# Row maxima between the key quarters: TensorE products replaced by GpSimd copies, GpSimd's context splits placed by round

## The chip, the cores and the metric

The kernel runs on the 8 NeuronCores of one Trainium2 chip. Each core takes 4 of the 32 batch elements and runs the same program; the cores don't talk to each other. The metric is device time in microseconds of the slowest core.

## The reference

One layer of a perceiver-like model on x (32 x 64 x 256): cross attention to a long context with a bias, a gated causal attention over 64 tokens, and a mixture of 8 experts. The part that is touched is the cross attention, cut here to its core:

```python
q = jnp.einsum('bld,dhk->blhk', layernorm(x), wq) + bq     # 64 queries, 16 heads of 16
k = jnp.einsum('bld,dhk->blhk', ctx, wk) + bk               # ctx: 1601 keys of 256
v = jnp.einsum('bld,dhk->blhk', ctx, wv) + bv
logits = jnp.einsum('bqhd,bkhd->bhqk', q / 4, k) + bias      # bias (1, 16, 64, 1601)
attn = jax.nn.softmax(logits, axis=-1)
out = jnp.einsum('bhqk,bkhd->bqhd', attn, v) @ wo + bo
```

## The kernel before

The cross attention of a core runs in 32 rounds (`NROUND`): 4 batch elements (called batches here, `b`), 8 rounds each (`ROUNDS`, round `s` of a batch). A round handles 32 queries of 8 heads (4 row groups of 32 rows, `NR`). The 128 partitions of a score bank are four quarters of 32 partitions (`QS_PARTS`, `QR`): quarter a holds the same 32 queries against a quarter of the keys. So VectorE's running maximum `top` (128 partitions x 4) is a maximum over one quarter only, and the four quarters of a query stand 32 partitions apart.

A round R on each engine, in the order in which it is written out by hand:

- TensorE (`step`, L410): `turn_tops(R)` transposes `top` into PSUM (L365); `score(R+1)` (L357) fills the four score banks; `spread_tops(R)` writes the negated row maximum back to all four quarters by four small products (L370); every fourth round `fold_heads` (L399, L402); then the projections of the context that `events_at(R)` lists (L320), and in rounds 1 and 2 of every four a half of `weigh` (L388). `score(R+1)` and `turn_tops(R)` wait until VectorE has read all of round R's logits.
- VectorE (`step`, L590): four `logits` (L557: score + bias, with the maximum), the first half of the transpose of the round before (`turn`, L572), `largest(R)` (L564: maximum over the quarters, negated), the second half, and in some rounds the scaling of heads.
- ScalarE: `keep_spread(R)` copies the spread maxima to `neg_max` (L490), then two exponentials (L496), the first eviction of a projection, two exponentials, and the other evictions (L474 keys, L481 values). In round 4 of a batch (`HIGH_AT`) it also casts the second half of the next batch's context (`context_high`, L463).
- GpSimd does little: for batch 1, 2, 3 in turn, as data arrive, the high parts of the first half of the context (`context_high`, L299), and the low parts of all four pieces (`context_low`, L293); it has no part in a round. `high0` and `high1` below are the two casts of the first half, `low0` to `low3` the four subtractions.
- SyncE issues the DMAs of the context; the load of a half waits until TensorE has projected the half before (`p_filled`).

The projections of batch b+1 lie in rounds 4 to 7 of batch b and in rounds 0 to 3 of b+1. Those of the first half wait for `low0` and `low1` (`c_ready`), those of the second for `low2` and `low3`. In the last batch the steps of the gated attention are woven in (`meanwhile`); on GpSimd these ran after all of the cross attention's (two memsets of 128x1024, a root of 128x1, two copies of 128x256).

Of the kernel before, what the change touches and what calls it, by code (L numbers as in the profile page):

```python
# [13 lines left out]
P = 128  # L14
# [132 lines left out]
def cross_attention(nc, dram, sb, bank, sem, keep):  # L147
# [32 lines left out]
    top = [sb(late, f"top{r}", [P, NR]) for r in range(2)]  # L180
    neg_row = [sb(late, f"neg_row{r}", [P, QR]) for r in range(2)]
    neg_max = [sb(late, f"neg_max{r}", [P, NR]) for r in range(2)]
# [6 lines left out]
    score_bank, proj_bank, out_bank, small_bank = bank[0:4], bank[4:6], bank[6], bank[7]  # L189
    folded_at, sums_at, tops_at = slice(P, P + NR * HD), slice(P + NR * HD, P + NR * HD + NR), slice(0, P)  # L190
    spread_at = [slice(P + NR * r, P + NR * (r + 1)) for r in range(2)]
    heads_at = slice(BANK - P, BANK)
# [9 lines left out]
    s_filled, s_read = sem("s_filled"), sem("s_read")  # L202
    tops_turned, neg_ready, neg_spread, neg_kept = sem("tops_turned"), sem("neg_ready"), sem("neg_spread"), sem("neg_kept")
    exp_done, turned = sem("exp_done"), sem("turned")
# [83 lines left out]

    def gpsimd(pool):
        def context_low(b, i):  # L290
            k, cols = PARTS[i]
            pool.wait_ge(c_high[i // KC], KC * b + i % KC + 1)
            nc.gpsimd.tensor_tensor(cT[1][:, k, cols], raw_c[:, k, cols], cT[0][:, k, cols].bitcast(F32),  # L293
                                    ALU.subtract).then_inc(c_ready, 1)

        def context_high(b, i):
# [12 lines left out]
                                bo_x[:, :].rearrange("p (a n) -> p a n", a=1).to_broadcast([P, NT, D]), ALU.add).then_inc(keep.bo_added, 1)  # L309
        for b in range(1, B):  # L310
            for i in range(KC):
                context_high(b, i)
            for i in range(2 * KC):
                context_low(b, i)

    def tensor(pe, meanwhile):
# [43 lines left out]

        def turn_tops(R):
            pe.wait_ge(s_read, NR * (R + 1))
            if R:
                pe.wait_ge(neg_kept, R)
            nc.tensor.matmul(small_bank[0:NR, tops_at], top[R % 2][:, :], ident[:, :], start=True, stop=True).then_inc(tops_turned, 1)  # L365

        def spread_tops(R):
            pe.wait_ge(neg_ready, R + 1)
            for a in range(QS_PARTS):
                last = nc.tensor.matmul(small_bank[a * QR:(a + 1) * QR, spread_at[R % 2]], neg_row[R % 2][0:NR, :],  # L370
                                        ident[0:NR, 0:NR], start=True, stop=True)
            last.then_inc(neg_spread, 1)

        def weigh(n, part):
# [35 lines left out]
        def step(R):  # L410
            n, g = divmod(R, GROUPS)
            turn_tops(R)
            if R + 1 < NROUND:
                score(R + 1)
            spread_tops(R)
            if g == 3 and n:
# [41 lines left out]
    def scalar(act, meanwhile):  # L458
# [28 lines left out]

        def keep_spread(R):
            act.wait_ge(neg_spread, R + 1)
            nc.scalar.copy(neg_max[R % 2][:, :], small_bank[:, spread_at[R % 2]]).then_inc(neg_kept, 1)  # L490
            act.wait_ge(neg_kept, R + 1)
            if R >= TOTALS:
                act.wait_ge(folded, (R - TOTALS) // GROUPS + 1)
# [11 lines left out]
        def step(R):  # L505
            n, g = divmod(R, GROUPS)
            todo = events_at(R)
            if g == 3 and n:
                keep_product(n - 1)
            keep_spread(R)  # L510
            for r in range(NR // 2):
# [38 lines left out]
    def vector(dve, meanwhile):  # L550
# [9 lines left out]
        def largest(R):  # L560
            dve.wait_ge(tops_turned, R + 1)
            if R >= 2:
                dve.wait_ge(neg_spread, R - 1)
            nc.vector.tensor_reduce(neg_row[R % 2][0:NR, :], small_bank[0:NR, tops_at].rearrange("p (a q) -> p q a", a=QS_PARTS),  # L564
                                    AX.X, ALU.max, negate=True).then_inc(neg_ready, 1)
# [77 lines left out]
def gated_attention(nc, dram, sb, bank, sem, keep, cross):  # L643
# [88 lines left out]
    def twice(pool, j):  # L732
# [3 lines left out]
        last.then_inc(twice_ready, 1)  # L736

    def gpsimd(pool):

        pool.wait_ge(*cross["projected"])  # L740

        norm_root(pool, 0)
        zero(pool, 0)
        twice(pool, 0)
# [353 lines left out]

    meanwhile = Phase(meanwhile_sync, None, meanwhile_tensor, meanwhile_scalar, meanwhile_vector)
    return Phase(None, gpsimd, tensor, scalar, vector, {"added": (w_added, NT), "first_tile": (o_filled, KV)}), meanwhile  # L1100
# [368 lines left out]
def build_program(nc, dram, out):  # L1469
    with ExitStack() as ctx:  # L1470
# [135 lines left out]
```

## Time and profile before

| | us |
|---|---|
| Median of 3 runs | 357.66 (355.47 to 358.57) |
| The profiled execution: device time | 358.31 |
| its span on the slowest core (core 6) | 356.4 |
| spans of the 8 cores | 351.8 to 356.4 |
| busy on core 6: TensorE / VectorE / ScalarE / GpSimd | 323.2 / 259.4 / 225.5 / 37.6 |

All rows below are of core 6. Times in rows are microseconds from the start of the span; "x" counts instructions; in brackets stands how long the engine sat idle before an instruction and what it waited for. PE is TensorE, DVE VectorE, ACT ScalarE, POOL GpSimd, SPq the DMA queue of SyncE. Consecutive instructions of one kind overlap, so the price of a step in a row of steps is the distance of the starts, not the duration.

### The profile page before, as it was taken

To read this page: it belongs to the slowest core of one execution; us is meant where nothing else is said; L and a number is where in the kernel's file an instruction comes from. 1 tells how busy PE (TensorE), PEld (TensorE's weight loads), DVE (VectorE), ACT (ScalarE), POOL (GpSimd) and SP (SyncE) were. 2 spreads that over 40 slices of the span, in tenths; PEclk is the share of its full clock that TensorE was granted. 3 is DMA by queue.
4 is the path that set the end of the run, shared out by engine and by line. 5 is a ranking of instruction groups with operands and counts; after the bars stand their busy time and mean duration, and the time that the engine had idled before them with its cause. 6 is when DMAs were issued, how large, how long until landed. Compare 5 with 4: busy or idle time off the path is not lost.

```text
span 356.4 us, 9952 instructions; the slowest of 8 cores (351.8 to 356.4 us)
## 1 busy us (share of the span) xinstructions
PE 323.2 (91%) x4064; PEld 273.9 (77%) x4064; DVE 259.4 (73%) x619; ACT 225.5 (63%) x664; POOL 37.6 (11%) x38
## 2 busy tenths in 40 slices
PE   1659999999999999997598869999999999999997
PEld 0537877776777778784377647888899999999996
DVE  2534888899979998789965556576248879998862
ACT  2525789887978788786553616548444977865460
POOL 1010054050213204000220001000000000000000
PEclk9966999999999999999589969999999999999999
DMA  6991392030302030005616070006037655664000
GB/s 152 313 298 50 84 342 83 4 90 3 99 4 90 2 99 5 2 2 122 247 23 217 2 243 0 0 3 210 28 120 251 189 181 209 235 237 120 0 2 29
DMA packets 21356, 39.08 MB, mean 110 GB/s; under 512 B 2752, under 2 KB 15168, under 8 KB 21184
## 3 DMA queue, kind: packets, MB, share of 16 engines
q1 hardware_dynamic: 20608, 38.19, 33.3%
q8 instruction: 32, 0.52, 0.6%
q10 hardware_dynamic: 704, 0.27, 0.3%
q14 instruction: 12, 0.10, 0.1%
HBM read 38.19 MB, written 0.26 MB: 108 GB/s over the span
## 4 chain that ended last, share of the span: by engine, by line
PE 82%; DVE 8%; issue 3%; DMA 3%; ACT 1%; SPq 1%; POOL 0%; DVEq 0%; ACTq 0%
PE bank L320 20%; PE bank L1332 11%; PE bank L1293 11%; PE bank L388 7%; PE bank L357 6%; PE bank L788 5%; PE bank L853 4%; DMA raw_c<-in_ctxT 3%; DVE probs L557 3%; PE bank L365 2%; PE bank L1275 2%; PE bank L815 2%; DVE PT L572 2%; PE bank L1315 2%; PE bank L370 2%
## 5 line engine op out<-in xcount | busy, mean ns | idle before, releaser
L496 ACT ACTIVATE probs<-probs,neg_max 128x416 f32<-128x416 f32 x128 | 81.0, 634 | 1.0
L557 DVE CUSTOM_DVE_ANT_0 probs<-bank,bias 128x416 f32<-128x416 f32 x128 | 67.8, 585 | 7.0 <-PE bank L357 5.8
L572 DVE STREAM_TRANSPOSE PT<-probs 128x832 f32<-128x832 f32 x64 | 66.2, 1034 | 7.5 <-PE bank L388 6.7
L1373 ACT ACTIVATE h_raw<-bank,b 128x256 f32<-128x256 f32 x56 | 25.1, 534 | 14.9 <-PE bank L1293 14.9
L357 PE MATMUL bank<-KT,QM 32*32 32x416 f32 x1024 | 33.5, 555 | 0.8 <-ACT KT L474 0.8
L1192 DVE TENSOR_TENSOR w_low<-raw_w,w_high 128x2048 fp32r<-128x2048 f32 x14 | 32.0, 2287 | 1.0 <-ACT w_high L1349 0.8
L1293 PE MATMUL bank<-allT_high,w_high 128*128 128x256 f32 x112 | 31.6, 282 | 0.0
L1332 PE MATMUL bank<-w_high,hT_high 128*128 128x256 f32 x112 | 31.5, 281 | 0.0
L1332 PE MATMUL bank<-w_high,hT_low 128*128 128x256 f32 x112 | 31.4, 281 | 0.0
L1332 PE MATMUL bank<-w_low,hT_high 128*128 128x256 f32 x112 | 31.4, 281 | 0.0
L1293 PE MATMUL bank<-allT_high,w_low 128*128 128x256 f32 x112 | 31.4, 280 | 0.0
L1293 PE MATMUL bank<-allT_low,w_high 128*128 128x256 f32 x112 | 31.3, 279 | 0.0
L320 PE MATMUL bank<-wv_high,cT_high 128*128 128x256 f32 (+1 forms) x104 | 30.9, 297 | 0.0
L320 PE MATMUL bank<-wv_high,cT_low 128*128 128x256 f32 (+1 forms) x104 | 29.1, 280 | 0.0
L490 ACT COPY neg_max<-bank 128x4 f32<-128x4 f32 x32 | 5.2, 162 | 37.9 <-PE bank L370 37.7
L320 PE MATMUL bank<-wv_low,cT_high 128*128 128x256 f32 (+1 forms) x104 | 29.1, 280 | 0.0
L320 PE MATMUL bank<-cT_high,wk_high 128*128 128x384 f32 (+2 forms) x64 | 24.7, 386 | 3.6 <-ACT KT L474 1.9
L388 PE MATMUL bank<-PT,V 128*32 128x128 f32 (+1 forms) x832 | 27.3, 284 | 0.3 <-DVE PT L572 0.3
L293 POOL TENSOR_TENSOR cT_low<-raw_c,cT_high 128x768 fp32r<-128x768 f32 (+1 forms) x12 | 22.7, 1917 | 38.0 <-ACT cT_high L463 38.0
L977 ACT ACTIVATE A<-bank,a_neg_top 128x64 f32<-128x64 f32 x64 | 19.2, 330 | 11.2 <-DVE a_neg_top L965 11.2
L1373 ACT ACTIVATE hT_high<-bank,b 128x256 fp32r<-128x256 f32 x56 | 25.5, 549 | 0.0
L370 PEld LDWEIGHTS bank<-ident,neg_row 4*32 4x32 f32 x256 | 10.2, 105 | 19.8 <-DVE neg_row L564 14.4
(148 smaller groups left out, 756.3 us busy)
## 6 DMA issues: line engine op xcount, KB each, us to landing
raw_w<-in_w SPq DMA_DIRECT2D x16, 1024.0 KB, 7.2
bias<-in_bias SPq DMA_DIRECT2D x8, 832.0 KB, 13.8
raw_c<-in_ctxT SPq DMA_DIRECT2D x8, 417.0 KB, 5.0
raw_c<-in_ctxT SPq DMA_DIRECT2D x8, 384.0 KB, 4.9
a_wo<-in_a_wo SPq DMA_DIRECT2D x1, 2048.0 KB, 10.3
a_wq<-in_a_wq SPq DMA_DIRECT2D x1, 1536.0 KB, 12.2
b<-in_b SPq DMA_DIRECT2D x1, 1024.0 KB, 4.7
a_wk<-in_a_wk SPq DMA_DIRECT2D x1, 512.0 KB, 5.3
```

The costliest lines, as they stand in the source:

```text
L293: nc.gpsimd.tensor_tensor(cT[1][:, k, cols], raw_c[:, k, cols], cT[0][:, k, cols].bitcast(F32), ALU.subtract).then_inc(c_ready, 1)
L320: last = nc.tensor.matmul(to, left(k, x), right(k, y), start=(i == 0), stop=(i == len(todo) - 1))
L357: last = nc.tensor.matmul(score_bank[r][a * QR:(a + 1) * QR, 0:ST * QR], QM[rows, c, b, h2, at:at + QR], keys_of(n)[rows, :, a, :], start= ...
L388: last = nc.tensor.matmul(out_bank[r * PR:(r + 1) * PR, 0:P], V[b % 2][0:rows, t, (NR * c + r) * PR:(NR * c + r + 1) * PR], turned_for(n, ...
L496: nc.scalar.activation(probs[R % 2][:, r, :], probs[R % 2][:, r, :], ACT.Exp, bias=neg_max[R % 2][:, r:r + 1], accum_out=total[:, R % TOTA ...
L557: nc.vector.tensor_tensor_reduce(probs[R % 2][:, r, :], score_bank[r][:, 0:ST * QR], bias[:, R % ROUNDS, r, :], 1.0, LOWEST, ALU.add, ALU. ...
L572: nc.vector.transpose(PT[:, slot_of(R) // 2, slot_of(R) % 2, parts, :].rearrange("p r q -> p (r q)"), probs[R % 2][:, parts, :].rearrange( ...
L977: last = nc.scalar.activation(A[r][:, h, :], score_bank[m % 2][:, h * LQ:(h + 1) * LQ], ACT.Exp, bias=neg_top[r][:, h:h + 1], accum_out=to ...
L1192: engine.tensor_tensor(w[1][:, :, :], raws[n][e % 2][:, :, :], w[0][:, :, :].bitcast(F32), ALU.subtract).then_inc(w_low[n], 1)
L1293: last = nc.tensor.matmul(to, left(k, x), right(k, y), start=(i == 0), stop=(i == len(todo) - 1))
L1332: last = nc.tensor.matmul(down_to(e, j), hT[r][x][:, f, j * P:(j + 1) * P], w2[r][y][:, f, :], start=(f == 0 and i == 0), stop=(f == FC - ...
L1373: last = nc.scalar.activation(to[:, half, :], up_bank[q][:, half * TOK:(half + 1) * TOK], ACT.Relu, bias=b1[:, e, 2 * q + half:2 * q + hal ...
```

## The change

The maxima leave TensorE and PSUM. GpSimd copies the four quarters of `top` side by side to partitions 0 to 31 (`move_tops`: four copies of 32x4), VectorE's `largest` reduces that tile in SBUF, and GpSimd copies the result to the four quarters of `neg_max` (`spread_tops`: four more). Each copy waits for the one before it. ScalarE's exponentials wait for the spread alone.

GpSimd thereby takes part in every round, and its splits of the next context get fixed places: `SPLITS` and `FIRST_SPLITS` (the latter for batch 0) name for (round, 0) what runs ahead of that round's moves, and for (round, 1) what runs behind its spread. GpSimd's part of the gated attention moves into the rounds of the last batch (`ZERO_AT`, `ROOT_AT`, `TWICE_AT`).

```diff
+FIRST_SPLITS = {(3, 1): ["high0", "high1", "low0"], (4, 1): ["low1"], (5, 1): ["low2", "low3"]}
+SPLITS = {(0, 1): ["high0", "high1"], (1, 1): ["low0"], (2, 1): ["low1"], (5, 0): ["low2"], (5, 1): ["low3"]}
+ZERO_AT, ROOT_AT, TWICE_AT = (3, 1), (5, 0), (6, 1)
...
-    neg_row = [sb(late, f"neg_row{r}", [P, QR]) for r in range(2)]
+    by_quarter = [sb(late, f"by_quarter{r}", [QR, QS_PARTS, NR]) for r in range(2)]
+    neg_row = [sb(late, f"neg_row{r}", [QR, NR]) for r in range(2)]
...
-        for b in range(1, B):
-            for i in range(KC):
+        def move_tops(R):
+
+            pool.wait_ge(s_read, NR * (R + 1))
+            if R >= 2:
+                pool.wait_ge(neg_ready, R - 1)
+            for a in range(QS_PARTS):
+                if a:
+                    pool.wait_ge(tops_moved, QS_PARTS * R + a)
+                nc.gpsimd.tensor_copy(by_quarter[R % 2][:, a, :], top[R % 2][a * QR:(a + 1) * QR, :]).then_inc(tops_moved, 1)
+
+        def spread_tops(R):
+            pool.wait_ge(neg_ready, R + 1)
+            pool.wait_ge(tops_moved, QS_PARTS * (R + 1))
+            if R >= 2:
+                pool.wait_ge(exp_done, NR * (R - 1))
+            for a in range(QS_PARTS):
+                if a:
+                    pool.wait_ge(neg_spread, QS_PARTS * R + a)
+                nc.gpsimd.tensor_copy(neg_max[R % 2][a * QR:(a + 1) * QR, :], neg_row[R % 2][:, :]).then_inc(neg_spread, 1)
+
+        def split_context(b, what):
+            i = int(what[-1])
+            if what[:-1] == "high":
                 context_high(b, i)
-            for i in range(2 * KC):
+                pool.wait_ge(c_high[i // KC], KC * b + i % KC + 1)
+            else:
                 context_low(b, i)
+                pool.wait_ge(c_ready, 2 * KC * b + i + 1)
+
+        pool.wait_ge(keep.bo_added, 1)
+        for R in range(NROUND):
+            b, s = divmod(R, ROUNDS)
+            splits = {} if b == B - 1 else SPLITS if b else FIRST_SPLITS
+            for what in splits.get((s, 0), []):
+                split_context(b + 1, what)
+            if b == B - 1:
+                meanwhile(pool, s, 0)
+            move_tops(R)
+            spread_tops(R)
+            pool.wait_ge(neg_spread, QS_PARTS * (R + 1))
+            for what in splits.get((s, 1), []):
+                split_context(b + 1, what)
+            if b == B - 1:
+                meanwhile(pool, s, 1)
...
         def step(R):
             n, g = divmod(R, GROUPS)
-            turn_tops(R)
             if R + 1 < NROUND:
                 score(R + 1)
-            spread_tops(R)
...
-        def keep_spread(R):
-            act.wait_ge(neg_spread, R + 1)
-            nc.scalar.copy(neg_max[R % 2][:, :], small_bank[:, spread_at[R % 2]]).then_inc(neg_kept, 1)
-            act.wait_ge(neg_kept, R + 1)
+        def wait_largest(R):
+            act.wait_ge(neg_spread, QS_PARTS * (R + 1))
...
         def largest(R):
-            dve.wait_ge(tops_turned, R + 1)
+            dve.wait_ge(tops_moved, QS_PARTS * (R + 1))
             if R >= 2:
-                dve.wait_ge(neg_spread, R - 1)
-            nc.vector.tensor_reduce(neg_row[R % 2][0:NR, :], small_bank[0:NR, tops_at].rearrange("p (a q) -> p q a", a=QS_PARTS),
+                dve.wait_ge(neg_spread, QS_PARTS * (R - 1))
+            nc.vector.tensor_reduce(neg_row[R % 2][:, :], by_quarter[R % 2][:, :, :].rearrange("q a r -> q r a"),
                                     AX.X, ALU.max, negate=True).then_inc(neg_ready, 1)
...
+    def meanwhile_gpsimd(pool, a, f):
+
+        if (a, f) == ZERO_AT:
+            pool.wait_ge(*cross["projected"])
+            zero(pool, 0)
+            pool.wait_ge(zeroed, 2)
+        if (a, f) == ROOT_AT:
+            norm_root(pool, 0)
+            pool.wait_ge(std_ready, 1)
+        if (a, f) == TWICE_AT:
+            twice(pool, 0)
+            pool.wait_ge(twice_ready, 1)
```

## Rows read from the trace of the kernel before

**Rows 1.** Windows by batch: length, busy us of PE, PEld, DVE, ACT, POOL; clock; DMA.
```profile
24.83:67.92 43.09, 40.50 (x611) 31.91 (x612) 32.92 (x89) 30.73 (x87) 10.46 (x7) 0.90 0.39 129
67.92:106.61 38.69, 37.72 (x705) 29.22 (x704) 34.85 (x95) 31.50 (x93) 9.19 (x6) 1.00 0.15 45
106.61:146.71 40.10, 39.13 (x716) 30.65 (x715) 34.75 (x95) 31.97 (x94) 9.21 (x6) 1.00 0.14 43
146.71:187.97 41.26, 35.25 (x647) 25.77 (x645) 36.00 (x99) 27.25 (x85) 4.93 (x7) 0.88 0.31 92
```
**Rows 2.** Timeline of PE in round 9: start, us, line, tile, count.
```profile
74.86 0.38 PE L365 MATMUL bank<-ident,top 128*4 128x128 f32 x2
75.17 0.98 PE L357 MATMUL bank<-KT,QM 32*32 32x416 f32 x32
75.94 0.40 PE L370 MATMUL bank<-ident,neg_row 4*32 4x4 f32 x8
76.27 0.38 PE L320 MATMUL bank<-wv_high,cT_high 128*128 128x256 f32 x1
...
79.43 0.38 PE L365 MATMUL bank<-ident,top 128*4 128x128 f32 x2
```
**Rows 3.** Timeline of DVE in round 10, from its logits to the next.
```profile
77.03 0.59 DVE L557 CUSTOM_DVE_ANT_0 probs<-bank,bias 128x416 f32<-128x416 f32 x1
...
79.08 0.08 DVE L557 DVE_READ_ACCUMULATOR2_ANT top<- 128x1 f32 x1
...
80.04 0.24 DVE L564 TENSOR_REDUCE neg_row<-bank 4x32 f32<-4x128 f32 x1
80.21 1.02 DVE L572 STREAM_TRANSPOSE PT<-probs 128x832 f32<-128x832 f32 x1
81.26 0.59 DVE L557 CUSTOM_DVE_ANT_0 probs<-bank,bias 128x416 f32<-128x416 f32 x1
```
**Rows 4.** Groups by line and form on POOL: count | busy us, mean ns | idle before.
```profile
L299 POOL CAST cT_high<-raw_c 128x768 fp32r<-128x768 f32 x6 | 5.0, 830 | 46.3 <-DMA raw_c<-in_ctxT 46.2
...
L735 POOL COPY xn_twice<-a_xnT 128x256 f32<-128x256 f32 x4 | 1.5, 398 | 7.8 <-ACT a_xnT L946 7.8
```
**Rows 5.** Timeline of POOL's first memsets, and of a root after DVE.
```profile
0.74 0.10 POOL L301 MEMSET minus_half<- 128x2 f32 x1 [0.29 <-POOLq L1598]
0.90 0.42 POOL L303 MEMSET KT<- 128x384 f32 x1
...
215.64 0.15 DVE L933 TENSOR_SCALAR a_std<-a_mv 128x1 f32<-128x1 f32 x1
215.87 0.55 POOL L938 TENSOR_TENSOR a_std<-a_std,minus_half 128x1 f32<-128x1 f32 x1 [29.89 <-DVE a_std L933]
```
**Rows 6.** Timeline of ACT and POOL from round 12's exponentials to the subtraction.
```profile
90.54 0.65 ACT L496 ACTIVATE probs<-probs,neg_max 128x416 f32<-128x416 f32 x1
...
95.65 1.99 POOL L293 TENSOR_TENSOR cT_low<-raw_c,cT_high 128x834 fp32r<-128x834 f32 x1 [15.19 <-ACT cT_high L463]
```
**Rows 7.** Timeline of the context's DMA issue and POOL's second copy of it.
```profile
71.05 1.75 SPq L258 DMA_DIRECT2D raw_c<-in_ctxT  x2
...
76.02 0.83 POOL L299 CAST cT_high<-raw_c 128x768 fp32r<-128x768 f32 x1 [0.35 <-DMA raw_c<-in_ctxT]
```
**Rows 8.** Timeline of PE: the first projection of batch 1's context.
```profile
51.41 0.45 PE L320 MATMUL bank<-cT_high,wk_high 128*128 128x384 f32 x1
```
**Rows 9.** Windows of 2 us in the last batch, columns as in rows 1.
```profile
166.00:168.00 2.00, 0.39 (x2) 0.00 (x0) 2.00 (x10) 1.95 (x7) 0.00 (x0) 1.00 1.13 254
170.00:172.00 2.00, 0.00 (x0) 0.00 (x0) 1.90 (x9) 2.00 (x7) 0.35 (x1) 0.50 1.07 409
180.00:182.00 2.00, 2.00 (x47) 1.26 (x46) 1.64 (x5) 0.66 (x3) 0.74 (x2) 0.97 0.00 0
```
**Rows 10.** Timeline of PE: turn_tops of rounds 30 and 31.
```profile
179.81 0.52 PE L365 MATMUL bank<-ident,top 128*4 128x128 f32 x2
...
186.76 0.38 PE L365 MATMUL bank<-ident,top 128*4 128x128 f32 x2
```

More of the change, by code:

```diff
@@ L189, in cross_attention @@
     score_bank, proj_bank, out_bank, small_bank = bank[0:4], bank[4:6], bank[6], bank[7]
-    folded_at, sums_at, tops_at = slice(P, P + NR * HD), slice(P + NR * HD, P + NR * HD + NR), slice(0, P)
-    spread_at = [slice(P + NR * r, P + NR * (r + 1)) for r in range(2)]
+    folded_at, sums_at = slice(P, P + NR * HD), slice(P + NR * HD, P + NR * HD + NR)
     heads_at = slice(BANK - P, BANK)
@@ L202, in cross_attention @@
     s_filled, s_read = sem("s_filled"), sem("s_read")
-    tops_turned, neg_ready, neg_spread, neg_kept = sem("tops_turned"), sem("neg_ready"), sem("neg_spread"), sem("neg_kept")
+    tops_moved, neg_ready, neg_spread = sem("tops_moved"), sem("neg_ready"), sem("neg_spread")
     exp_done, turned = sem("exp_done"), sem("turned")
@@ L287, in sync, with gpsimd @@
             meanwhile(sp, b)
-    def gpsimd(pool):
+    def gpsimd(pool, meanwhile):
         def context_low(b, i):
@@ L359, in score @@
                 last.then_inc(s_filled, 1)
[L361 to L372, printed above, removed]
         def weigh(n, part):
@@ L509, in step @@
                 keep_product(n - 1)
-            keep_spread(R)
+            wait_largest(R)
             for r in range(NR // 2):
@@ L736, in twice @@
         last.then_inc(twice_ready, 1)
+    def meanwhile_gpsimd(pool, a, f):
[9 more added lines that the diff above has]
+            pool.wait_ge(twice_ready, 1)
     def gpsimd(pool):
[L740 to L744, printed above, removed]
         pool.wait_ge(*cross["scored"])
@@ L1097, in scalar @@
             meanwhile(act, n)
-    meanwhile = Phase(meanwhile_sync, None, meanwhile_tensor, meanwhile_scalar, meanwhile_vector)
+    meanwhile = Phase(meanwhile_sync, meanwhile_gpsimd, meanwhile_tensor, meanwhile_scalar, meanwhile_vector)
     return Phase(None, gpsimd, tensor, scalar, vector, {"added": (w_added, NT), "first_tile": (o_filled, KV)}), meanwhile
@@ L1519, in _ @@
         def _(pool):
-            cross.gpsimd(pool)
+            cross.gpsimd(pool, meanwhile.gpsimd)
             gated.gpsimd(pool)
```

## Prediction

> **What bounds the kernel now.** I read the cores first, then a table of windows by batch of the cross-attention, then one round on TensorE and one on VectorE, then what GpSimd charges for small work, and last the clock.
>
> A batch is eight rounds. The four windows [rows 1] start at the first logits of rounds 0, 8, 16 and 24; the last ends where TensorE takes up the gate projection (L796), the first work after the last round's small products. Second and third batch: TensorE busy 37.7 of 38.7 us and 39.1 of 40.1, VectorE 34.8, ScalarE 31.5 to 32.0, GpSimd 9.2. So TensorE is first, but VectorE has only 4 us of air per batch.
>
> A TensorE round, by starts [rows 2]: turn_tops 0.31 (74.86 to 75.17), scores 0.77, spread_tops 0.33, projections and weighing to 79.43. The two steps that go away hold 0.64 of 4.57 us.
>
> A VectorE round without a wait [rows 3]: 77.03 to 81.26, 4.23 us: four logits 2.05 (the accumulator that releases the maxima ends 0.08 after the next start), first transpose 0.96 (79.08 to 80.04), reduce 0.17, second transpose 1.05. All 27 rounds from round 4 to 30 can fall to about this and no lower: that is where the relief of TensorE stops.
>
> **What is taken off.** 32 turn_tops and 32 spread_tops, 0.64 each pair: 20.5 us of TensorE work. On ScalarE 32 small copies of neg_max go; they stand where ScalarE waits for the maxima anyway, so I count nothing for them. In the second batch TensorE then needs 38.7 - 8 x 0.64 = 33.6, VectorE 8 x 4.23 plus 0.5 for heads = 34.3. If nothing else changed, the batch would shrink by 4.4. The rest of the working is what eats that.
>
> **Price of a GpSimd step.** No copy of 32x4 is in the trace. Two copies are: 398 ns for 256 elements a partition, 830 ns for 768 [rows 4]. Slope 0.84 ns an element, so 0.18 us is left at none; I take 0.18 for four elements. Each copy waits for the one before: an awaited memset started 0.16 us after the start of the memset it waited for, which took 0.10, so the wait adds 0.06 [rows 5]. A chained step is 0.24. Bounds: below, that memset's 0.16; above, the 0.55 us of a 128x1 power [rows 5] plus 0.06 = 0.61. A copy is nearest to the copies, so 0.24; I keep 0.16 to 0.33 for the range. Entry: VectorE's value ended at 215.79 and GpSimd began at 215.87, 0.08; for the exit, which no row here shows alone, I take half of it, 0.04 [rows 5].
>
> Four copies are 3 x 0.24 + 0.18 = 0.90. From the start of the first transpose: 0.08 + 0.08 + 0.90 + 0.04 = 1.10 until `largest` may run, against the 0.96 which the transpose covers. `largest` now reads 16 elements of SBUF instead of 128 of PSUM; I take 0.15 (0.05 to 0.17). New VectorE round: 2.05 + 1.10 + 0.15 + 1.05 = 4.35, 0.12 over today's free round. Behind the waiting `largest` stand the second transpose and the next logits, and TensorE's next scores wait for those. After `largest`, 0.15 + 0.08 + 0.90 + 0.05 = 1.2 us pass until the exponentials. The second transpose needs the fourth exponential 3.15 later, 4.35 after `largest`; it comes up 4.35 + 0.15 after it, so this just fits.
>
> The Trainium skill has a rule that bears on the 0.18: Perfetto Trace Analysis, section GPSIMD Engine Instruction, calls a GpSimd instruction's span unreliable and wants start-to-start spacing. By that rule the span minus the overlap counts, and the sum would be the 357.7 of the rival whose chain hides; by the span it is the 364.8 below. No pair of chained copies in this trace decides it; each copy here waits for the completion of the last, so I keep the span.
>
> **Where GpSimd's queue holds a round.** It works strictly in order now: splits, moves, spreads. Three places.
>
> *Round 5 of batches 1 and 2 (rounds 13, 21).* `low2` stands ahead of move_tops and waits for ScalarE's first cast of the second half, which ScalarE issues behind round 4's exponentials and evictions. Today the exponentials of round 12 start at 90.54 and the subtraction at 95.65, 5.11 later, and takes 1.99 [rows 6]. Then entry 0.08 and four copies 0.90: `largest(13)` runs 8.1 after the exponentials of 12, that is 9.3 after `largest(12)`, where a free round has 4.35. The hold is 4.95 us, and VectorE can't make it up. Today the same subtraction runs beside everything.
>
> *Round 0 of batches 1 and 2.* The high copies wait for a context DMA issued when TensorE ends the last projection of the first half: issue 71.05, second copy begun 76.02, 5.0 later [rows 7]; it ends 5.8 after the issue. With 4.35 rounds that is about 1.6 us later than move_tops of the next round wants GpSimd. In batch 2 less competes with the load; I take half, 0.8.
>
> *Batch 0.* `low1` now comes after spread_tops(4), and TensorE's first projection of context 1 waits for it. Today this projection starts at 51.41 [rows 8]. New: TensorE's rounds 0 to 3 save 0.64 each at full clock and some 2 us together, for they start at half, but `high0` waits for spread_tops(3), by my count about 44.0; two copies (0.83 [rows 4]) and `low0` (768 elements to the 834 that take 1.99 [rows 6]: 1.85) bring 47.7, the moves 48.7, spread 49.8, `low1` 51.8. So the 2 us are given back in one TensorE wait of 3.7 us. Then `low2` and `low3` (4.0) stand ahead of round 6's moves. I get round 8 at 68.3, 0.4 later than today.
>
> The memsets, the root and the doubled copies in the last batch cost nothing: they lie between a round's spread and the next moves, which is 4.35 - 1.10 - 1.2 = 2.1 us, and the longest pair is two memsets of 1024 elements, 1.1 each by the 0.42 of 384 [rows 5]. If this cover went, 2.2 once.
>
> **The clock.** TensorE's granted clock was 1.00 in 166 to 168, where it worked 0.39 of 2 us, then 0.50 with no work in 170 to 172, and 0.97 only in 180 to 182 [rows 9]. So some 10 us at 1.2 GHz go with a stretch in which TensorE had little to do. Its new round is 33.6 / 8 = 4.2 us on the mean, so a hold of 4.95 leaves it nearly 5 us of nothing in round 13, and less in round 21, which projects one tile pair more. I expect the same fall there; of the 10 us about half lie after work has begun again (an estimate), so 2.5 us of work are lost, of which 0.2 finds air: 2.3 each. The wait in batch 0 may do it as well; half chance of 1.8, 0.9.
>
> **The sum**, against each window of today:
> - Batch 0: 0.4 + 0.9 = +1.3.
> - Batch 1: 8 x 4.35 + 0.5 + 1.6 + 4.95 + 0.4 (an allowance for the transpose of round 14, which waits for the weighing behind two key projections) = 42.3 against 38.7, +3.6; clock +2.3.
> - Batch 2: 34.8 + 0.5 + 0.8 + 4.95 + 0.4 = 41.5 against 40.1, +1.4; clock +2.3.
> - Batch 3: no splits. Six rounds of 4.35 and 1.9 of the 2.2 us that VectorE has besides its rounds (36.0 - 8 x 4.23 [rows 1, 3]) bring the logits of round 30 to 28.0 and their end to 30.0; TensorE is free 0.7 later. Its step of round 30 took 179.81 to 186.76 [rows 10], 6.3 without the two steps: 37.0, and 0.4 of folding, 37.4 against 41.3, -3.8 (rounded down). The last round's maxima no longer queue behind TensorE.
>
> Together +7.1. The span is 356.4, the profiled execution 358.3 and the median 357.7, 0.6 less. I put the sum on the median: 364.8 us. What follows the window is unchanged.
>
> **Rivals.**
> *The clock holds.* For it: in batches 1 and 2 it was 1.00 throughout [rows 1]. Against it: a wait of nearly 5 us is more than the 1.6 of 2 us that preceded that fall [rows 9]. Without 0.9 + 4.6: 359.3.
> *The chain hides (the other side).* If a step is 0.16, the moves need 0.08 + 0.08 + 0.64 + 0.04 = 0.84 and fit under the 0.96 transpose; with a reduce of 0.05 a round is 2.05 + 0.96 + 0.05 + 1.05 = 4.11, 27 x 0.24 = 6.5 less, and the holds shrink by 0.6: 357.7, and 352.2 when no half-rate stretch follows. It decides from a step of 0.19 down. For it: memsets of 0.10. Against: a copy must read.
> *A dearer step.* At 0.33 the moves take 1.46, 0.36 more a round: 27 x 0.36 = 9.7, with the holds 375. For it: GpSimd's power at 0.55. Against: that is other arithmetic. The Trainium skill names a cause, SBUF — State Buffer, section Who interferes with whom: a VectorE instruction with two SBUF inputs or in a two-port mode blocks GpSimd wholly. No run here shows it: the 830 ns casts ran beside VectorE's rounds undisturbed [rows 4, 7], and the logits read one operand from PSUM.
>
> **Chances.** Forecast 0.45 (its own range 360 to 370, a fifth of it under 361.2), clock holds 0.22, chain hides 0.18 (two thirds of it faster), dearer step 0.15. One per cent is about what a measurement of this kernel can tell: 354.1 to 361.2. Faster 0.12; same 0.09 + 0.22 + 0.06 = 0.37; slower 0.36 + 0.15 = 0.51. Leaving out the chain at its best (0.12) and half of the dear step (0.08) gives 354 to 372.
>
> **What would show it.** Copies on GpSimd of 0.18 us at starts 0.24 apart; VectorE rounds of 4.35 with some 0.14 of waiting ahead of the reduce; one wait of about 5 us ahead of `largest` in rounds 13 and 21, released by GpSimd behind `low2`; TensorE at 0.5 right after; batch windows of 44.4, 44.6, 43.8 and 37.4 us. I am wrong if rounds 13 and 21 show no such wait, if free rounds are under 4.2 or over 4.6, or if the clock stays at 1.00.

## The result and the profile after

The changed kernel takes 370.9 us (370.0 to 373.0), the kernel before, on the same chip, 358.1: 1.038 times as long, 95% interval 1.031 to 1.045. The forecast of 364.8 had the direction and only half of the size. The profiled execution has a span of 368.1 us, on core 1. Times and ratios leave out executions in a slower state of the chip (one of five of e5 below, two of ten of e10).

Windows by batch of core 1 after, columns as in [rows 1]; they begin at the first logits of rounds 0, 8, 16 and 24 and end at the gate projection, now L830:

```profile
22.33:68.66 46.33, 37.96 (x528) 29.88 (x529) 32.55 (x89) 29.92 (x79) 21.92 (x71) 0.88 0.46 136
68.66:116.21 47.55, 39.58 (x633) 30.70 (x632) 34.20 (x94) 29.52 (x82) 20.61 (x70) 0.90 0.12 37
116.21:162.21 46.00, 39.10 (x634) 29.00 (x633) 34.12 (x95) 30.80 (x85) 20.64 (x70) 0.93 0.13 38
162.21:200.60 38.39, 30.85 (x565) 21.67 (x563) 35.73 (x99) 26.38 (x77) 15.02 (x69) 0.87 0.32 90
```

| window | before [rows 1] | forecast | after |
|---|---|---|---|
| batch 0 | 43.1 | 44.4 | 46.3 |
| batch 1 | 38.7 | 44.6 | 47.6 |
| batch 2 | 40.1 | 43.8 | 46.0 |
| batch 3 | 41.3 | 37.4 | 38.4 |

The windows grew by 15.1 us, the span by 11.7: core 1 came to its first logits 2.5 us earlier than core 6 before, and what follows the windows took 0.9 less. Only the last batch, which splits nothing, got faster. The clock, 1.00 in batches 1 and 2 before, is 0.90 and 0.93 there. No engine is full in them any more: TensorE works 39.6 of 47.6 us.

GpSimd's groups, on core 1 after (count, busy us, mean ns, idle before):

```profile
L332 POOL COPY neg_max<-neg_row 32x4 f32<-32x4 f32 x128 | 23.4, 183 | 22.3 <-DVE neg_row L590 16.5
...
L322 POOL COPY by_quarter<-top 32x4 f32<-32x4 f32 x128 | 22.7, 177 | 51.6 <-issue 40.7 <-POOL cT_low L296 2.5 <-DVE top L583 1.6
```

The copies cost what was forecast: 0.18 us alone, 0.89 to 0.90 for four in a chain. VectorE's timeline from round 12 to round 14 shows a round without a hold and one with:

```profile
93.56 1.04 DVE L598 STREAM_TRANSPOSE PT<-probs 128x832 f32<-128x832 f32 x1
94.69 0.17 DVE L590 TENSOR_REDUCE neg_row<-by_quarter 32x4 f32<-32x16 f32 x1
94.79 1.02 DVE L598 STREAM_TRANSPOSE PT<-probs 128x832 f32<-128x832 f32 x1
...
97.96 1.03 DVE L598 STREAM_TRANSPOSE PT<-probs 128x832 f32<-128x832 f32 x1
104.01 0.17 DVE L590 TENSOR_REDUCE neg_row<-by_quarter 32x4 f32<-32x16 f32 x1 [5.02 <-POOL by_quarter L322]
...
113.92 1.04 DVE L598 STREAM_TRANSPOSE PT<-probs 128x832 f32<-128x832 f32 x1 [2.29 <-PE bank L418]
```

In round 12 the reduction starts 1.13 us after the first transpose (93.56 to 94.69), 0.1 after its end; in round 13 it waits 5.02 us. The third wait is round 14's transpose, which needs a weighing that TensorE has not done. GpSimd's timeline shows the causes, first in round 9, then in round 13:

```profile
77.33 0.82 POOL L302 CAST cT_high<-raw_c 128x768 fp32r<-128x768 f32 x1 [4.38 <-DMA raw_c<-in_ctxT]
78.32 0.83 POOL L302 CAST cT_high<-raw_c 128x768 fp32r<-128x768 f32 x1 [0.16 <-DMA raw_c<-in_ctxT]
79.21 0.89 POOL L322 COPY by_quarter<-top 32x4 f32<-32x4 f32 x4
...
94.92 0.90 POOL L332 COPY neg_max<-neg_row 32x4 f32<-32x4 f32 x4 [0.27 <-DVE neg_row L590]
101.04 1.98 POOL L296 TENSOR_TENSOR cT_low<-raw_c,cT_high 128x834 fp32r<-128x834 f32 x1 [5.22 <-ACT cT_high L491]
103.08 0.89 POOL L322 COPY by_quarter<-top 32x4 f32<-32x4 f32 x4
```

In both the moves stand right behind a split that waited for someone else, 4.4 us for a transfer and 5.2 us for ScalarE's cast. TensorE stops in the hold too: its scores for round 15 wait 3.7 us for VectorE, and then its clock falls (a line of PE's timeline, then a 2-us window of core 1: clock, DMA share and GB/s last):

```profile
107.35 0.99 PE L400 MATMUL bank<-KT,QM 32*32 32x416 f32 x32 [3.69 <-DVE top L583]
...
110.00:112.00 2.00, 2.00 (x7) 1.58 (x5) 1.63 (x8) 2.00 (x8) 0.19 (x2) 0.50 0.00 0
```

In batch 0 TensorE's first projection for the next batch sat idle for `low1`, as forecast:

```profile
50.07 0.45 PE L363 MATMUL bank<-cT_high,wk_high 128*128 128x384 f32 x1 [3.78 <-POOL cT_low L296]
```

### The profile page after: what moved, and what is told of

The parts are those of the page before. It is cut to its first block and busy times, and to the rows that moved or that the text cites. A ratio compares the mean times of both kernels' runs of the same rounds, so it can differ in the third digit from the quotient of the medians.

```text
span 368.1 us, 9590 instructions; the slowest of 8 cores (363.2 to 368.1 us)
## 1 busy us (share of the span) xinstructions
PE 315.9 (86%) x3744; PEld 266.4 (72%) x3744; DVE 257.2 (70%) x619; ACT 220.8 (60%) x632; POOL 83.8 (23%) x294
## 5 line engine op out<-in xcount | busy, mean ns | idle before, releaser
L400 PE MATMUL bank<-KT,QM 32*32 32x416 f32 x1024 | 34.7, 570 | 24.8 <-DVE top L583 22.1
L322 POOL COPY by_quarter<-top 32x4 f32<-32x4 f32 x128 | 22.7, 177 | 51.6 <-issue 40.7
L1407 ACT ACTIVATE h_raw<-bank,b 128x256 f32<-128x256 f32 x56 | 25.3, 539 | 15.3 <-PE bank L1327 11.7
L363 PE MATMUL bank<-wv_high,cT_high 128*128 128x256 f32 (+1 forms) x104 | 32.6, 313 | 1.5 <-ACT KT L502 1.5
L363 PE MATMUL bank<-cT_high,wk_high 128*128 128x384 f32 (+2 forms) x64 | 26.0, 406 | 8.1 <-POOL cT_low L296 4.3
L400 PEld LDWEIGHTS bank<-KT,QM 32*32 32x32 f32 x1024 | 8.0, 107 | 32.9 <-DVE top L583 26.3
L363 PE MATMUL bank<-wv_low,cT_high 128*128 128x256 f32 (+1 forms) x104 | 30.7, 295 | 0.0
L363 PE MATMUL bank<-wv_high,cT_low 128*128 128x256 f32 (+1 forms) x104 | 30.4, 293 | 0.0
L332 POOL COPY neg_max<-neg_row 32x4 f32<-32x4 f32 x128 | 23.4, 183 | 22.3 <-DVE neg_row L590 16.5
L363 PEld LDWEIGHTS bank<-wv_high,cT_high 128*128 128x128 f32 (+1 forms) x104 | 20.7, 199 | 10.3 <-issue 10.2
L418 PEld LDWEIGHTS bank<-PT,V 128*32 128x32 f32 (+1 forms) x832 | 23.8, 117 | 4.7 <-DVE PT L598 1.9
```

What stands on the lines that cost most here:

```text
L322: nc.gpsimd.tensor_copy(by_quarter[R % 2][:, a, :], top[R % 2][a * QR:(a + 1) * QR, :]).then_inc(tops_moved, 1)
L332: nc.gpsimd.tensor_copy(neg_max[R % 2][a * QR:(a + 1) * QR, :], neg_row[R % 2][:, :]).then_inc(neg_spread, 1)
L363: last = nc.tensor.matmul(to, left(k, x), right(k, y), start=(i == 0), stop=(i == len(todo) - 1))
L400: last = nc.tensor.matmul(score_bank[r][a * QR:(a + 1) * QR, 0:ST * QR], QM[rows, c, b, h2, at:at + QR], keys_of(n)[rows, :, a, :], start= ...
L418: last = nc.tensor.matmul(out_bank[r * PR:(r + 1) * PR, 0:P], V[b % 2][0:rows, t, (NR * c + r) * PR:(NR * c + r + 1) * PR], turned_for(n, ...
L1407: last = nc.scalar.activation(to[:, half, :], up_bank[q][:, half * TOK:(half + 1) * TOK], ACT.Relu, bias=b1[:, e, 2 * q + half:2 * q + hal ...
```

## The experiments

All ratios are to the kernel before on the same chip. The round lengths are distances between first logits, in us, on core 1 (before: core 6); 4.33 is a round that VectorE sets. These are rows of one core in one execution: over the eight cores of the changed kernel round 9 takes 6.15 to 7.03 us and round 11 4.54 on four cores and 5.9 on the four whose clock fell there.

| | ratio (95%) | median us | R5 | R6 | R8 | R9 | R11 | R13 | R14 | R15 | batch 1 |
|---|---|---|---|---|---|---|---|---|---|---|---|
| before | 1 | 358.1 | 4.97 | 4.99 | 4.72 | 4.39 | 5.25 | 4.96 | 4.89 | 5.95 | 38.7 |
| after | 1.038 (1.031 to 1.045) | 370.9 | 8.19 | 6.79 | 5.77 | 6.86 | 5.90 | 9.24 | 4.34 | 6.71 | 47.6 |
| e1 | 1.021 (1.017 to 1.024) | 364.2 | 9.32 | 6.79 | 5.81 | 6.29 | 4.54 | 4.56 | 6.72 | 6.01 | 42.7 |
| e2 | 1.020 (1.016 to 1.024) | 363.5 | 8.19 | 6.78 | 5.62 | 4.33 | 4.55 | 9.23 | 4.33 | 7.60 | 44.4 |
| e3 | 1.034 (1.031 to 1.038) | 368.7 | 8.18 | 6.79 | 5.79 | 6.15 | 4.54 | 9.22 | 4.33 | 6.74 | 45.5 |
| e4 | 0.971 (0.968 to 0.974) | 346.5 | 4.57 | 5.36 | 4.33 | 4.33 | 4.53 | 4.57 | 5.29 | 5.16 | 36.9 |
| e5 | 1.030 (1.027 to 1.032) | 366.3 | 6.68 | 6.78 | 6.05 | 6.21 | 5.09 | 9.24 | 4.33 | 5.51 | 45.2 |
| e6 | 1.001 (0.999 to 1.003) | 356.5 | 8.18 | 6.78 | 5.67 | 4.33 | 4.55 | 4.56 | 6.73 | 5.50 | 40.1 |
| e7 | 1.027 (1.025 to 1.030) | 365.9 | 4.57 | 6.79 | 5.62 | 7.07 | 5.87 | 9.22 | 4.34 | 6.74 | 47.6 |
| e8 | 0.978 (0.976 to 0.981) | 348.5 | 4.57 | 5.50 | 4.32 | 4.33 | 4.54 | 4.55 | 5.42 | 5.50 | 37.4 |
| e9 | 1.002 (0.999 to 1.005) | 357.2 | 4.81 | 5.26 | 4.72 | 4.38 | 5.26 | 4.96 | 5.17 | 5.78 | 38.8 |
| e10 | 1.007 (1.004 to 1.010) | 358.7 | 5.41 | 5.59 | 4.79 | 4.80 | 5.01 | 4.79 | 5.61 | 5.51 | 40.2 |
| e11 | 1.031 (1.024 to 1.038) | 368.1 | 8.19 | 6.80 | 5.16 | 5.39 | 4.54 | 9.24 | 4.33 | 6.78 | 44.2 |
| e12 | 0.970 (0.968 to 0.972) | 345.6 | 4.33 | 5.49 | 4.25 | 4.26 | 4.62 | 4.32 | 5.42 | 5.27 | 36.5 |

### e1: the subtraction of round 5 behind the spread

```diff
-SPLITS = {..., (5, 0): ["low2"], (5, 1): ["low3"]}
+SPLITS = {..., (5, 1): ["low2", "low3"]}
```

> One edit: in the contexts of batches 2 and 3 the subtraction low2 stands behind the spreading copies of round 5 of its batch, with low3, and no longer ahead of the moving copies. Theory (fixed places hold the copies): low2 has ScalarE's cast long before, so the hold ahead of the reduction in rounds 13 and 21 (5.0 us in the changed kernel) is gone, rounds 13 and 21 fall from 9.25 to 4.4 us, and round 14 and 22 hold for at most 0.5 us because two subtractions of 1.82 us stand behind the spreading. Without the idle stretch TensorE keeps its clock there, so rounds 15 and 23 lose some of their 6.75 us too. Together 9 to 11 us: about 361 us against 370.9. Rival A (the GpSimd work is what costs, wherever it stands): the hold moves whole into rounds 14 and 22, 369 to 371 us. Rival B (the copies' latency is the loss): the holds hide nothing that the latency doesn't bring back, 367 to 370 us.

1.021 instead of 1.038, some 6 us. Round 13 is free (9.24 to 4.56), but round 14 takes 2.4 us more: two subtractions stand there in a row. GpSimd in round 13, then VectorE's reduction of round 14, on core 1:

```profile
96.46 0.90 POOL L332 COPY neg_max<-neg_row 32x4 f32<-32x4 f32 x4 [0.27 <-DVE neg_row L590]
98.19 4.03 POOL L296 TENSOR_TENSOR cT_low<-raw_c,cT_high 128x834 fp32r<-128x834 f32 x2 [0.83 <-ACT cT_high L491]
102.28 0.89 POOL L322 COPY by_quarter<-top 32x4 f32<-32x4 f32 x4
...
103.20 0.17 DVE L590 TENSOR_REDUCE neg_row<-by_quarter 32x4 f32<-32x16 f32 x1 [2.03 <-POOL by_quarter L322]
```

I had expected 0.5 us there: even behind the spread the cast was 0.83 us late, and the two took 4.0, not 3.6. Between a spread and the next moves GpSimd has 2.3 us, room for one subtraction.

### e2: the casts one round later

```diff
-SPLITS = {(0, 1): ["high0", "high1"], (1, 1): ["low0"], (2, 1): ["low1"], ...}
+SPLITS = {(1, 1): ["high0", "high1"], (2, 1): ["low0"], (3, 1): ["low1"], ...}
```

> One edit: for batches 2 and 3 the casts high0 and high1 stand behind round 1 of a batch instead of round 0, low0 behind round 2 and low1 behind round 3; low2 and low3 stay where they hold rounds 13 and 21. Theory (the casts waited for the context's transfer, which lands some 77 us in, 0.4 us before the reduction of round 9 could have had its copies done): the hold of 2.6 us in round 9 and of 2.5 in round 17 goes, TensorE has no idle stretch there and rounds 11 and 19 fall from 5.9 to 4.55 us on the cores that showed a fall of the clock; rounds 9 and 17 go from 6.2 to 7.0 down to about 4.5. Together 4 to 7 us: about 365.5 us against 370.9. Rival: the subtractions come too late for the first projection in rounds 12 and 20, which waits instead: 369 to 372 us.

1.020, about 6.5 us, at the upper end of what was expected. Round 9 falls to 4.33 us and round 17 to 4.33: the transfer has landed when GpSimd asks for it.

```profile
75.49 0.90 POOL L332 COPY neg_max<-neg_row 32x4 f32<-32x4 f32 x4 [0.26 <-DVE neg_row L590]
76.45 1.73 POOL L302 CAST cT_high<-raw_c 128x768 fp32r<-128x768 f32 x2
78.67 0.89 POOL L322 COPY by_quarter<-top 32x4 f32<-32x4 f32 x4 [0.49 <-POOL cT_high L302]
```

### e3: no wait between the copies

```diff
-                if a:
-                    pool.wait_ge(tops_moved, QS_PARTS * R + a)
```

(and the same in `spread_tops`)

> One edit: the four moving copies no longer wait for one another, nor do the four spreading copies; VectorE and ScalarE wait for all four as before. Theory (holds and clock): the groups of four shrink from 0.90 us to 0.72 or less, a free round from 4.33 to 4.2 us; some 14 of the 31 rounds are free, so 1.5 to 3 us: 368 to 369.5 us, and the holds of 5.0 and 2.5 us stay. Rival (the chained step is the loss, in every round): 27 rounds win 0.25 us or more each and the time falls to 364 us or below. Other rival (the copies run one after the other in any case at 0.22 us a step): no change, 370.9 us.

The intervals of this run and of the changed kernel overlap, and the free rounds are the same (4.32 to 4.33). Four copies that wait for nothing take 0.88 us instead of 0.89: the 0.237 us from one copy to the next is GpSimd's own pace, not the wait's. My expected 0.72 was wrong; the second rival holds. So 1.034 is a second measure of nearly the same kernel, and differences below 0.01 to the 1.038 are to be read with care.

### e4: the chain without the splits

```diff
+            cols = slice(cols.start, cols.start + 8)     # in both splits
-SPLITS = {...}
+SPLITS = FIRST_SPLITS = {(3, 1): ["high0", "high1", "low0", "low1"], (5, 1): ["low2", "low3"]}
...
```

> The splits of the contexts of batches 1 to 3 on GpSimd are cut to 8 columns each and stand behind rounds 3 and 5 of each batch; TensorE multiplies the high parts in place of the low ones for these batches (as many products). What is left out: most of the conversion of three contexts, so its output is another one. It is the kernel with the copies' chain and no hold. Theory (holds and the clock that falls with them are the loss): rounds of batch 1 and 2 are 4.33 to 4.4 us where VectorE is free and up to 5.5 where TensorE's projections bound them, no granted clock of 0.5 before the last batch, and batches 1 and 2 take 37 to 39 us each instead of 46 to 47.5: 350 to 354 us in all, faster than before. Rival (the copies' chain on its own costs more than TensorE's products did): 358 us or more.

0.971: without the holds the kernel is 10 us faster than before, more than expected. On cores 0, 1 and 4 no 2-us window from 32 to 158 us is at a granted clock of 0.5; behind that, in the last batch, it falls as in the kernel before. VectorE's reductions from 22 to 185 us (idle before, and its cause), first the changed kernel:

```profile
L590 DVE TENSOR_REDUCE neg_row<-by_quarter 32x4 f32<-32x16 f32 x29 | 4.7, 163 | 20.9 <-POOL by_quarter L322 19.4
```

and then e4, on its slowest core:

```profile
L592 DVE TENSOR_REDUCE neg_row<-by_quarter 32x4 f32<-32x16 f32 x32 | 5.1, 159 | 3.6 <-POOL by_quarter L324 1.6
```

17 us of waiting for GpSimd are gone, and some 24 us of time (1.038 - 0.971 = 0.067 of 356). This kernel also lacks most of GpSimd's work, so it is a bound and no proof that the work can be had; e8 settles that.

### e5: filler products where TensorE waits

```diff
+FILLER_AHEAD = {4: 16}                                  # ahead of a round's projections
+FILLER = {7: 8, 9: 11, 13: 16, 17: 11, 21: 16}          # behind a round
...
+            for x in range(FILLER.get(R, 0)):
+                nc.tensor.matmul(small_bank[:, 0:P], ident[:, :], ident[:, :], start=True, stop=True)
```

> One edit: 128-column products of the identity with itself, into a bank that nobody reads, are put in TensorE's queue where the changed kernel leaves it idle: 16 ahead of the projections of round 4, 8 behind round 7, 11 behind rounds 9 and 17, 16 behind rounds 13 and 21 (0.21 us each at the full clock). The holds of VectorE stay. Theory (each hold costs twice, as a wait of VectorE and as a fall of TensorE's clock behind it): the granted clock stays at 1.00 up to the last batch, rounds 11 and 19 are 4.55 us on every core (5.9 with a fall), rounds 15 and 23 fall from 6.75 to 5.5 us, rounds 6 and 7 lose about 1 us; together 3 to 7 us, about 366 us against 370.9. Prediction's own price (2.3 us for each fall, five falls): 359 us. Rival (TensorE's lateness is hidden and only the holds count): 370 to 372 us.

On cores 0, 1, 5, 6 and 7 no 2-us window from 40 to 166 us is below 0.8, where core 1 of the changed kernel had six falls. On cores 2, 3 and 4 one fall was left, at 64 to 70 us, and core 2 is the slowest: its span is 364.1 us, those of the five 361.2 to 362.1. The gain of 1.038 - 1.030 = 0.9%, 3 us, is hardly clear of noise, as the two intervals touch, and it is a net one: the filler delays TensorE's own work, and round 11 takes 5.0 to 5.4 us on every core, for 4.54 on the cores of the changed kernel without a fall there. So the full price of the falls stays open. The gain shows behind the hold: round 15 falls from 6.71 to 5.51 us on core 1, round 5 from 8.19 to 6.68, and the transpose of round 14 waits 0.78 us instead of 2.29 on core 2. The holds of 5 us did not move (core 2):

```profile
101.77 0.17 DVE L596 TENSOR_REDUCE neg_row<-by_quarter 32x4 f32<-32x16 f32 x1 [5.01 <-POOL by_quarter L324]
110.17 1.04 DVE L604 STREAM_TRANSPOSE PT<-probs 128x832 f32<-128x832 f32 x1 [0.78 <-PE bank L420]
```

### e6: both moves together

e1's and e2's edits in one kernel.

> Both moves of e1_low2_later and e2_high_later together: casts behind round 1, low0 and low1 behind rounds 2 and 3, low2 and low3 behind round 5. Those two runs stood at 1.0206 and 1.0199 times the kernel before, the changed kernel at 1.038. Theory (the holds are separate losses that add): 1.038 - 0.0175 - 0.018 = 1.0025, 357.5 us; rounds 9, 11, 13, 17, 19, 21 at 4.3 to 4.6 us, and a hold of 2.0 us left in rounds 14 and 22, where two subtractions of 2.0 us each stand ahead of the moves. Rival (one hold hides another, TensorE's work bounds the batch): 361 us or more.

1.001 (1.0025 expected): the two savings add within the error, so the holds of rounds 9 and 17 and those of rounds 13 and 21 are separate losses, and the change of places alone brings the kernel back to the time before. Left are batch 0 and the hold in round 14.

### e7: one subtraction of batch 0 on VectorE

```diff
-FIRST_SPLITS = {(3, 1): ["high0", "high1", "low0"], (4, 1): ["low1"], (5, 1): ["low2", "low3"]}
+FIRST_SPLITS = {(3, 1): ["high0", "high1", "low0"], (5, 1): ["low2", "low3"]}
+ON_VECTOR = {4: (1, 1)}
...
+            if R in ON_VECTOR:                            # behind the logits of round 4
+                nc.vector.tensor_tensor(cT[1][:, k, cols], raw_c[:, k, cols], cT[0][:, k, cols].bitcast(F32),
+                                        ALU.subtract).then_inc(c_ready_vector, 1)
```

> One edit, in batch 0 only: the subtraction low1 for the context of batch 1 goes from GpSimd (behind the spread of round 4, done at 50.0 us) to VectorE (behind the logits of round 4, done at about 46.2 us). In the changed kernel TensorE's first projection for batch 1 sits 3.8 us waiting for it, and its clock falls behind that. Theory: the projections start 3.8 us earlier, round 5 falls from 8.2 to 9.2 us to about 5, the hold of 2 us in round 6 behind low2 and low3 stays; 3 to 5 us: about 367 us against 370.9. Rival (round 5 is bound by the load of the contexts and biases, the 16 DMA engines being busy all the time from 44 to 52 us): no change, 370 to 371.5 us.

1.027, some 4 us for one instruction. Round 5 falls from 8.19 to 4.57, so it was not bound by the load; round 4, in which VectorE now subtracts, grows from 5.14 to 5.81. TensorE's wait ahead of its first projection is 0.64 us instead of 3.78:

```profile
48.06 0.41 PE L369 MATMUL bank<-cT_high,wk_high 128*128 128x384 f32 x1 [0.64 <-issue]
```

### e8: GpSimd does one subtraction a gap, VectorE the others

```diff
+SPLITS = {(1, 1): ["high0", "high1"], (2, 1): ["low0"], (3, 1): ["low1"], (5, 1): ["low2"]}
+FIRST_SPLITS = {(3, 1): ["high0", "high1", "low0"], (5, 1): ["low2"]}
+ON_VECTOR = {4: (1, 1), 6: (1, 3), 14: (2, 3), 22: (3, 3)}
... (VectorE's code as in e7)
```

> All of it: the places of e6_both_later for casts, low0 and low1, the VectorE subtraction of e7_first_on_vector in round 4, and low3 of every context on VectorE behind the logits of rounds 6, 14 and 22, so that GpSimd has only low2 (2.0 us) behind round 5. VectorE pays some 0.9 us for each. Theory (the change's own saving is there, as the run with the chain alone showed with 0.971 of the kernel before; what ate it is GpSimd's order): no hold over 1 us, clock at 1.00 up to the last batch, 350 to 353 us, faster than before. Rival (VectorE is the engine that bounds the rounds, and pays more than 0.9 us each, or waits there for ScalarE's cast): 355 to 358 us, no better than before.

0.978 (0.976 to 0.981), 348.5 us: faster than both, with all the work done, and below the 350 to 353 expected. VectorE's reductions wait 3.3 us in all on core 7, its slowest, 1.2 for GpSimd:

```profile
L599 DVE TENSOR_REDUCE neg_row<-by_quarter 32x4 f32<-32x16 f32 x32 | 5.0, 158 | 3.3 <-POOL by_quarter L328 1.2
```

### e9: the same help for the kernel before

`ON_VECTOR` as in e8, in the kernel before.

> The kernel before, with its row maxima on TensorE and its GpSimd queue that only splits, plus the one thing that e8_vector_shares added beside the places: low1 of the first and low3 of every next context go to VectorE behind the logits of rounds 4, 6, 14 and 22. Theory (e8 owes its 0.978 to the maxima's move off TensorE, and VectorE's help only undoes GpSimd's holds): the kernel before has no hold to undo, TensorE bounds its batches (37.7 of 38.7 us busy), so VectorE's four subtractions bring nothing but an earlier first projection in batch 0: 354 to 357 us against 356. Rival (splitting the context faster is what wins, in either kernel): 350 us or below.

1.002 (0.999 to 1.005), no change; batch 1 takes 38.8 us as before. So e8's gain does not come from VectorE's subtractions alone: it needs the change, freed of GpSimd's holds. The change also moved GpSimd's part of the gated attention into the last batch's rounds, and no run separates that: of e8's 8 us some 3 lie in the last batch (37.5 to 38.5 us over the cores, 40.1 to 41.3 before). In batches 1 and 2, where it can't bear, e8 takes 37.4 and 38.4 us for 38.7 and 40.1.

### e10: two more steps in the chain

```diff
+MOVES = [0, 0, 0, 1, 2, 3]                              # e8, the first quarter copied three times
...
```

> e8_vector_shares with six chained moving copies a round in place of four (the first quarter is copied three times). Theory (a chained step is 0.237 us and the moves outlast the first transpose of VectorE): the wait ahead of the reduction grows by 0.47 us in every round that VectorE sets, free rounds go from 4.33 to 4.80 us, rounds that wait for TensorE (14, 15, 22, 23, the first eight) take less; 16 to 24 rounds of it, 7 to 11 us above e8_vector_shares' 348.5: 355.5 to 359.5 us. Rival (VectorE's waits for TensorE take the two steps up): 349 to 352 us.

1.007 against e8's 0.978, 10.3 us, at the upper end. The free round goes from 4.33 to 4.80, by two steps of 0.237. VectorE's waits by cause (total us, times, longest):

```profile
DVE neg_row L600 <- POOL by_quarter L329: 16.9, 31, 1.6
```

One step more in the moves costs 5 us of the whole.

### e11: the transfer without the casts

```diff
+            cols = slice(cols.start, cols.start + (8 if b > 1 else HALVES[0][1]))   # high0, high1
```

> The changed kernel with the casts high0 and high1 of the contexts of batches 2 and 3 cut to 8 columns (0.2 us or less each for 0.83); they still wait for the transfer, at their old places. What is left out: that cast, so the output is another one. Theory (the hold of rounds 9 and 17 is the transfer's landing plus two casts): of the 2.6 us in round 9 and 2.5 in round 17 some 1.0 to 1.3 stay, which is the landing alone; 2.5 to 4 us in all with what the clock gives back, about 367.5 us against 370.9. Rival (the landing alone sets it, the casts being hidden): 370 to 371 us. Other rival (the casts alone): the hold goes whole, as in e2_high_later, 364 us.

The time (1.031, interval 1.024 to 1.038) can't be told from the changed kernel's. The trace can, if all cores are read, as core 1 has the shortest round 9: the median over the cores is 5.9 us for round 9 (5.39 to 6.48) and 5.4 for round 17, between the 6.6 and 6.7 of the changed kernel and the 4.33 of e2. GpSimd on core 7, the slowest, still waits for the landing, and its round 9 takes 6.18:

```profile
76.47 0.19 POOL L303 CAST cT_high<-raw_c 128x8 fp32r<-128x8 f32 x1 [3.29 <-DMA raw_c<-in_ctxT]
77.68 0.19 POOL L303 CAST cT_high<-raw_c 128x8 fp32r<-128x8 f32 x1 [1.02 <-DMA raw_c<-in_ctxT]
```

So of holds of 2.3 and 2.4 us some 1.5 and 1.1 are the landing, the rest the casts and what hangs on them.

### e12: three copies each way

```diff
-                nc.gpsimd.tensor_copy(by_quarter[R % 2][:, a, :], top[R % 2][a * QR:(a + 1) * QR, :])
+                nc.gpsimd.tensor_copy(by_quarter[R % 2][0:QR, a, :], by_quarter[R % 2][a * QR:(a + 1) * QR, 0, :])   # a = 1, 2, 3
...
```

(the logits write their maxima into `by_quarter`, the reduction its result into `neg_max`; else e8)

> e8_vector_shares with three copies each way: the first quarter's maxima are written straight into the table that the reduction reads, and the reduction writes straight into the first quarter of the exponentials' bias. Theory (the moves outlast the first transpose by one step at most): three moves take 0.65 us and are done 0.9 us after the transpose starts, under its 1.03; the wait ahead of the reduction goes, free rounds fall from 4.33 to about 4.20, in 16 to 24 rounds: 2 to 3 us below e8_vector_shares, 345.5 to 346.5 us, 0.970 to 0.973 of the kernel before. Rival (TensorE sets the rounds once VectorE's fall under 4.33): 348 to 349 us, 0.977 to 0.980.

0.970 (0.968 to 0.972), 345.6 us: the best version. The free round is 4.12 to 4.26, and the reductions on core 0 wait 1.3 us in all:

```profile
L598 DVE TENSOR_REDUCE neg_max<-by_quarter 32x4 f32<-32x16 f32 x32 | 4.1, 127 | 1.3 <-POOL by_quarter L327 1.3
```

## Why the prediction was half right

**The GpSimd step: right.** 0.18 us a copy and 0.24 a step were forecast, 0.18 and 0.237 measured. The reduction came 1.13 us after the transpose (1.10), the free round took 4.33 (4.35). Neither the rival whose chain hides nor the dearer step happened. That the pace comes from the wait was wrong (e3), which changed nothing in the sum. The Trainium skill's rule (Perfetto Trace Analysis, section GPSIMD Engine Instruction), to go by the spacing of starts, gives the 0.237 here, more than the span of 0.18 and not less, so the gain that the prediction weighed by it did not come.

**Rounds 13 and 21: right.** 4.95 us each were forecast, 5.02 and 5.04 measured, behind `low2` waiting for ScalarE's cast.

**Rounds 9 and 17: the term that failed first.** "about 1.6 us later" and "I take half, 0.8" made 2.4 us; the waits measured 2.62 and 2.46, and taking them away with what hung on them gave 6.5 us (e2). Two slips. By [rows 1, 7] the load was issued 3.1 us into the batch and its second copy ended 5.8 later, at 8.9; four moves end at 9.9, and VectorE stands at the reduction at 7.4: 2.5, not 1.6. The half for round 17 had no row behind it: there the second cast began 8.05 us into the batch. And nothing was priced behind these holds, though TensorE stops in them too: rounds 11 and 19 then took 5.9 us on core 1, with the clock at half, for 4.55 where it held. Of 80 to 84 us, around the end of round 9's hold, TensorE had worked 1.5.

**Batch 0: +1.3 forecast, +3.2 measured.** The wait of TensorE was seen, 3.7 us forecast and 3.78 measured, and then set against 2 us saved. Undoing it gave 4 us (e7). What follows was counted for too little: the projections run at 1.2 GHz, then `low2` and `low3` hold VectorE for 2.0 us in round 6, and the clock falls again in round 8, which is 5.77 us long. And that the wait reaches into batch 1 was not counted at all: the load for batch 2 goes out 4.8 us into it (3.1 before), which puts off the end of round 9's hold. In e7 it goes out at 3.3 on five cores, and there rounds 8 and 9 take 10.4 to 11.1 us together; on the other three at 4.3 to 4.7, and they take 11.6 to 12.9, as in the changed kernel (11.9 to 12.8).

**The clock: too few falls, and their price is open.** Three places were forecast, at 2.3, 2.3 and half of 1.8, 5.5 us in all. There were six falls on core 1, two behind batch 0's waits and one behind each of rounds 9, 13, 17 and 21; core 5 had six too, the others four or five. Taking most of them away gave 3 us net (e5), which includes what the filler costs and one fall left on the slowest core, so 3 us is no price of all of them. The rival "the clock holds", 359.3, did not come either: e5's five cores without a fall still have spans of 361.2 to 362.1 us, for 351.8 to 356.4 in the kernel before.

**Batch 3: -3.8 forecast, -2.9 measured** (41.3 to 38.4), as rounds 25 to 29 take 4.5 to 5.6 us and not 4.35: the gated attention's steps stand there. That part was not tested.

So the relief of TensorE was there, as the argument had it: e8 and e9 show it at 0.978 against 1.002. The holds ate it. The sum failed because it put the holds of rounds 9 and 17 at 2.4 us for 5.1 measured and nothing behind them, and because it let batch 0's waits end in batch 0, while they also stop TensorE, which delays the load that the next hold waits for.

## What to carry to other kernels

A short step on a round's critical path should not share an in-order queue with work that waits for somebody else: place each bulk piece where its input is known to be there and where the gap is longer than the piece (here one subtraction of 2.0 us in 2.3). Price a hold by what every engine behind it does, not by the wait alone, and look whether it delays the load that the next hold waits for. Count chained steps: one small copy less in each direction was worth 0.8% here.

## What the hardware showed unexpectedly

VectorE's subtraction with both inputs in SBUF and GpSimd's work held each other up. In the kernel before, VectorE's first splits, beside an idle GpSimd, take 1.85 us for two; in e7 one takes 1.67 us, and GpSimd's four copies 1.50 instead of 0.89. Timelines of core 1 in e7:

```profile
45.31 1.83 POOL L302 TENSOR_TENSOR cT_low<-raw_c,cT_high 128x768 fp32r<-128x768 f32 x1
47.21 1.50 POOL L328 COPY by_quarter<-top 32x4 f32<-32x4 f32 x4
...
46.29 1.67 DVE L634 TENSOR_TENSOR cT_low<-raw_c,cT_high 128x768 fp32r<-128x768 f32 x1
```

and of the kernel before, on core 6:

```profile
12.38 1.85 DVE L623 TENSOR_TENSOR cT_low<-raw_c,cT_high 128x768 fp32r<-128x768 f32 x2
```

VectorE starts at 46.29 and gets 0.82 us after GpSimd's subtraction has ended (47.14 to 47.96), nearly the 0.93 that it needs alone; the copies behind it are 0.61 late. The Trainium skill, SBUF — State Buffer, section Who interferes with whom, says that a VectorE instruction with two SBUF inputs contends with GpSimd instructions that read SBUF, and that the order of issue decides who blocks. This trace agrees: GpSimd's subtraction was first, then VectorE's. The prediction had said that no run showed it, which held for its rows. In e8 VectorE's share is cheap in three of its four rounds: rounds 6, 14 and 22 take 5.50, 5.42 and 5.60 us on core 1, and 5.36, 5.29 and 5.60 in e4, which has no such share; round 4 takes 5.82 for 4.78.
